# Moving one convolution tap and one join add per turn from VectorE to GpSimd in a windowed-attention kernel, with the weight pieces spread over twelve turns

## What was changed

From the second turn on, VectorE takes 14 taps and GpSimd 6; ScalarE keeps 5. GpSimd also adds VectorE's second chain to its own sum, so that VectorE has one join add in place of two. The first turn keeps the old shares. The 17 weight pieces are split 3 in turn 0, 1 in each of turns 1 to 10 and 4 in turn 11 (before: 2 a turn in turns 0 to 7, and 1 in turn 8). Three of the four staging buffers are others, so VectorE no longer waits for the pieces before it adds the first residual; the second residual is loaded after the last piece has been split. In turn 0 the negation of the bias table comes after the split of q instead of between the join adds.

```diff
-DVE_TAPS, POOL_TAPS = 15, 5
-TAPS_BY = {-1: 7, 0: 11, 1: DVE_TAPS}
+TAPS_BY = {-1: 7, 0: 11, 1: 15}, {-1: 6, 0: 10, 1: 14}
+POOL_TAPS = 5, 6
+PIECES_AT = [3] + [1] * (TURNS - 2) + [4]
...
+        self.joined = t > 0
+        self.conv_steps = self.dve_taps + (1 if self.joined else 2)
+        self.pool_order = [("own", 0), ("own", 1)]
+        for n in range(max(self.pool_taps - 2, ACT_TAPS)):
+            self.pool_order += [("act", n)] if n < ACT_TAPS else []
+            self.pool_order += [("own", n + 2)] if n + 2 < self.pool_taps else []
+        self.pool_order += [("vector", 0)] if self.joined else []
...
-        stage = [t[:, 0:PIECE] for t in (*z, r, sq)]
+        stage = [t[:, 0:PIECE] for t in (z[1], r, sq2, y[1])]
...
             def q_split(t):
 
-                done = t.t * CONV_STEPS + DVE_TAPS
+                done, rest = t.conv0() + t.dve_taps, conv[(t.dve_taps - 1) % 2][:, :]
                 dve.wait_ge(v_conv, done)
-                dve.tensor_tensor(q_total, q_total, conv[0][:, :], ALU.add).then_inc(v_conv, 1)
-                if t.t == 0:
-                    nb = nbias[:, :, :, :].rearrange("p a b c -> p (a b c)")
-                    dve.wait_ge(s_tab, 32)
-                    dve.tensor_scalar(nb, nb, -1.0, None, ALU.mult).then_inc(s_setv, 1)
-                dve.wait_ge(v_conv, done + 1)
-                dve.wait_ge(g_conv, (t.t + 1) * POOL_STEPS)
-                dve.tensor_tensor(q_total, q_total, conv_pool[:, :], ALU.add).then_inc(v_conv, 1)
-                dve.wait_ge(v_conv, done + 2)
+                if t.joined:
+                    dve.wait_ge(g_conv, t.pool_end())
+                    dve.tensor_tensor(q_total, rest, conv_pool[:, :], ALU.add).then_inc(v_conv, 1)
+                else:
+                    dve.tensor_tensor(q_total, q_total, rest, ALU.add).then_inc(v_conv, 1)
+                    dve.wait_ge(v_conv, done + 1)
+                    dve.wait_ge(g_conv, t.pool_end())
+                    dve.tensor_tensor(q_total, q_total, conv_pool[:, :], ALU.add).then_inc(v_conv, 1)
+                dve.wait_ge(v_conv, t.conv0() + t.conv_steps)
...
+                    elif kind == "vector":
+                        pool.wait_ge(v_conv, t.conv0() + t.dve_taps - 1)
+                        pool.wait_ge(g_conv, done + t.added_by("vector", 0) - 1)
+                        pool.tensor_tensor(conv_pool[:, :], conv_pool[:, :], conv[t.dve_taps % 2][:, :], ALU.add).then_inc(g_conv, 1)
...
                     if part == "add0":
-
-                        dve.wait_ge(g_split, len(pieces))
                         add_proj(0, 0)
...
-                for n in range(PER_TURN * t.t, min(PER_TURN * (t.t + 1), len(pieces))):
+                for n in range(sum(PIECES_AT[:t.t]), sum(PIECES_AT[:t.t + 1])):
                     split_piece(n)
```

More of the change, by code:

```diff
@@ L89 @@
 FIRST_STEP, LAST_STEP = Q_AT - UPT, UNITS + FEAT_LAG + 1
-DVE_TAPS, POOL_TAPS = 15, 5
-TAPS_BY = {-1: 7, 0: 11, 1: DVE_TAPS}
 ACT_TAPS_AT = (-2, -1, -1, 0, 1)
+ACT_TAPS = len(ACT_TAPS_AT)
+TAPS_BY = {-1: 7, 0: 11, 1: 15}, {-1: 6, 0: 10, 1: 14}
+POOL_TAPS = 5, 6
 Q_SPLIT_AT = 3
[L96 to L101, removed]
+PIECES_AT = [3] + [1] * (TURNS - 2) + [4]
 LN0 = UNITS - 8
@@ L123, in __init__, with added_by, conv0, pool0 @@
         self.last = self.head == HEADS - 1
+        self.taps_by, self.pool_taps = TAPS_BY[t > 0], POOL_TAPS[t > 0]
+        self.dve_taps = max(self.taps_by.values())
+        assert self.dve_taps + self.pool_taps + ACT_TAPS == TAPS
+        self.joined = t > 0
[5 more added lines that the diff above has]
+        self.pool_order += [("vector", 0)] if self.joined else []
+    def added_by(self, kind, n):
+        before = self.pool_order[:self.pool_order.index((kind, n)) + 1]
+        return sum(2 if k == "own" and m else 1 for k, m in before)
+    def conv0(self):
+        return sum(t.conv_steps for t in ALL_TURNS[:self.t])
+    def pool0(self):
+        return sum(t.added_by(*t.pool_order[-1]) for t in ALL_TURNS[:self.t])
+    def pool_end(self):
+        return self.pool0() + self.added_by(*self.pool_order[-1])
 ALL_TURNS = [Turn(t) for t in range(TURNS)]
-def added_by(kind, n):
-    before = POOL_ORDER[:POOL_ORDER.index((kind, n)) + 1]
-    return sum(1 if k == "act" or m == 0 else 2 for k, m in before)
 def front_of(step):
@@ L316, in build @@
                 pieces.append((src[:, c:c + PIECE], fl[0][:, c:c + PIECE], fl[1][:, c:c + PIECE]))
-        PER_TURN = -(-len(pieces) // (TURNS - 3))
+        assert sum(PIECES_AT) == len(pieces)
         @block.sync
@@ L392, in _ @@
             load_x(2, 0)
-            for n in range(PER_TURN):
+            for n in range(PIECES_AT[0]):
                 load_piece(n)
@@ L410, in _ @@
                     load_x(t.g, t.head + 1)
-                for n in range(PER_TURN * (t.t + 1), min(PER_TURN * (t.t + 2), len(pieces))):
+                for n in range(sum(PIECES_AT[:t.t + 1]), sum(PIECES_AT[:t.t + 2])):
                     load_piece(n)
@@ L414, in _ @@
                     residual(0)
-                    residual(1)
             store_last(2)
@@ L420, in _ @@
                 store_last(p)
+            await_(g_split, len(pieces))
+            residual(1)
             for c in range(NPAIRS + 1):
@@ L666, in copy_q @@
                 if t.t >= 1:
-                    act.wait_ge(g_conv, t.t * POOL_STEPS)
+                    act.wait_ge(g_conv, t.pool0())
                 act.activation(qpad[:, 2:2 + WR, 2:2 + WR], src, ACT.Identity, bias=col("bq", t.head)).then_inc(a_q, 1)
@@ L676, in tap_product @@
                 if n < 2 and t.t > 0:
-                    act.wait_ge(g_conv, t.t * POOL_STEPS)
+                    act.wait_ge(g_conv, t.pool0())
                 if n >= 2:
-                    act.wait_ge(g_conv, t.t * POOL_STEPS + added_by("act", n - 2))
+                    act.wait_ge(g_conv, t.pool0() + t.added_by("act", n - 2))
                 act.wait_ge(a_q, t.t + 1)
-                k = DVE_TAPS + POOL_TAPS + n
+                k = TAPS - ACT_TAPS + n
                 act.activation(win(tap_act[n % 2][:, :]), tap_of(k), ACT.Copy, scale=col("dw", t.head * TAPS + k)).then_inc(a_tap, 1)
@@ L816, in conv_taps @@
                     if k >= 2:
-                        dve.wait_ge(v_conv, t.t * CONV_STEPS + k - 1)
+                        dve.wait_ge(v_conv, t.conv0() + k - 1)
                     out, w = conv[k % 2][:, :], col("dw", t.head * TAPS + k)
@@ L823, in conv_taps @@
                     else:
-                        to = q_total if k == DVE_TAPS - 2 else out
+                        to = q_total if k == t.dve_taps - 2 and not t.joined else out
                         ins = dve.scalar_tensor_tensor(win(to), tap_in_psum(k), w, win(out), ALU.mult, ALU.add)
@@ L846, in q_split @@
                 dve.tensor_tensor(q_lo[:, :], q_total, q_hi[:, :].bitcast(F32), ALU.subtract).then_inc(v_qs, 1)
+                if t.t == 0:
+                    nb = nbias[:, :, :, :].rearrange("p a b c -> p (a b c)")
+                    dve.wait_ge(s_tab, 32)
+                    dve.tensor_scalar(nb, nb, -1.0, None, ALU.mult).then_inc(s_setv, 1)
             def k_split(t, n):
@@ L988, in _ @@
                     scale_attended((s - TURN_LAG) // 2)
-                if t and k in TAPS_BY:
-                    conv_taps(t, TAPS_BY.get(k - 1, 0), TAPS_BY[k])
+                if t and k in t.taps_by:
+                    conv_taps(t, t.taps_by.get(k - 1, 0), t.taps_by[k])
                 b, p = pair_of(s)
@@ L1029, in conv_taps @@
             def conv_taps(t):
-                done = t.t * POOL_STEPS
+                done = t.pool0()
                 pool.wait_ge(a_q, t.t + 1)
@@ L1035, in conv_taps @@
                 else:
-                    pool.wait_ge(v_conv, t.t * CONV_STEPS)
-                for kind, n in POOL_ORDER:
+                    pool.wait_ge(v_conv, t.conv0())
+                for kind, n in t.pool_order:
                     if kind == "own":
-                        k = DVE_TAPS + n
+                        k = t.dve_taps + n
                         out, w = tap if n else conv_pool, col("dw", t.head * TAPS + k)
@@ L1043, in conv_taps @@
                         if n:
-                            pool.wait_ge(g_conv, done + added_by("own", n) - 1)
+                            pool.wait_ge(g_conv, done + t.added_by("own", n) - 1)
                             pool.tensor_tensor(conv_pool[:, :], conv_pool[:, :], tap[:, :], ALU.add).then_inc(g_conv, 1)
+                    elif kind == "vector":
+                        pool.wait_ge(v_conv, t.conv0() + t.dve_taps - 1)
+                        pool.wait_ge(g_conv, done + t.added_by("vector", 0) - 1)
+                        pool.tensor_tensor(conv_pool[:, :], conv_pool[:, :], conv[t.dve_taps % 2][:, :], ALU.add).then_inc(g_conv, 1)
                     else:
                         pool.wait_ge(a_tap, t.t * ACT_TAPS + n + 1)
-                        pool.wait_ge(g_conv, done + added_by("act", n) - 1)
```

(1 more changed line is left out.)

## The program it belongs to

```python
for i in range(NH):                       # 4 heads, in order
    if i > 0:
        feat = feat + chunks[i]
    q, k, v = split(conv1x1(feat, Wqkv[i], bqkv[i]))
    q = depthwise_conv5x5(q, Wdw[i]) + bdw[i]        # 25 taps
    attn = softmax(q^T k * SCALE + bias[i])
    feat = v @ attn^T
    feats.append(feat)
src2 = conv1x1(relu(concat(feats)), Wproj, bproj)
x = layernorm(src + src2)
out = layernorm(x + fc2(gelu(fc1(x))))    # 256 -> 2048 -> 256
```

## The kernel as it stood

| | before |
|---|---|
| time, median of 3 runs | 532.98 us (532.85 to 533.92) |
| profiled execution, its own time | 533.09 us |
| span of the slowest core in the profile | 531.3 us (cores 528.7 to 531.3) |
| busy over the span | TensorE 482.0 us (91%), VectorE 336.9 (63%), ScalarE 312.3 (59%), GpSimd 306.6 (58%) |
| busy from 85 to 100 us, of 15 us | TensorE 13.11, VectorE 14.18, ScalarE 13.45, GpSimd 12.25 |
| VectorE, one tap (L826), one join add (L833) | 0.412 us, 0.365 us |
| VectorE's join add with GpSimd's sum (L840) | 12 times, first at 17.9 us, last at 173.8 us |
| GpSimd idle before the first norm's power (L1072) | 11.94 us, until VectorE's vcol (L954) |

### One profiled run, no edit

One profiled execution on the slowest core, in us unless ns is written; L12 is line 12 of the kernel. 1 busy time (PEld: TensorE's weight loads), 2 busy tenths in 40 slices (PEclk: granted clock), 3 DMA queues, 4 the chain that ended last, 5 costly groups with the idle time before them and its releaser, 6 DMA issues.

```text
span 531.3 us, 10118 instructions; the slowest of 8 cores (528.7 to 531.3 us)
## 1 busy us (share of the span) xinstructions
PE 482.0 (91%) x3324; PEld 462.0 (87%) x3324; DVE 336.9 (63%) x921; ACT 312.3 (59%) x693; POOL 306.6 (58%) x408
## 2 busy tenths in 40 slices
PE   5389888888789979999999999999999999999991
PEld 4278777777678879999999999999999999999991
DVE  7579999999899772245455454454764656634333
ACT  4378898888899764443543544454445445455540
POOL 5978888887555214554654654654646546465541
PEclk9679999999999999999999999999999999999996
DMA  8552444554223412010020020020110200000000
GB/s 195 149 156 71 126 124 113 125 130 105 70 70 87 121 42 87 1 31 1 2 86 1 0 88 1 1 88 1 48 41 1 78 2 25 2 2 27 1 27 22
DMA packets 21204, 31.24 MB, mean 59 GB/s; under 512 B 2622, under 2 KB 11966, under 8 KB 21152
## 3 DMA queue, kind: packets, MB, share of 16 engines
q1 hardware_dynamic: 21152, 30.60, 21.0%
HBM read 16.48 MB, written 6.89 MB: 44 GB/s over the span
## 4 chain that ended last, share of the span: by engine, by line
PE 71%; DVE 15%; DMA 4%; issue 3%; ACT 3%; POOL 3%; SPq 1%; DVEq 0%; ACTq 0%; POOLq 0%
PE bank L597 27%; PE bank L610 26%; DVE conv L826 5%; PE bank L548 4%; DVE nscore L868 3%; PE bank L515 3%; PE bank L485 2%; PE bank L574 2%; PE bank L447 2%; DMA q_stack<-q_lo 2%; PE bank L498 1%; PE bank L577 1%; ACT prob L714 1%; DMA vecs<-in_vec 1%; DVE x_in L892 1%
## 5 line engine op out<-in xcount | busy, mean ns | idle before, releaser
L1097 POOL TENSOR_TENSOR k_room<-x_in,h_hi 128x392 fp32r<-128x392 f32 (+2 forms) x144 | 148.5, 1031 | 146.5 <-ACT x_in L755 142.2
L752 ACT ACTIVATE h_hi<-bank,vecs 128x392 fp32r<-128x392 f32 (+2 forms) x144 | 80.4, 559 | 161.4 <-PE bank L597 161.2
L597 PE MATMUL bank<-z_hi,w1h 128*128 128x392 f32 (+2 forms) x288 | 95.6, 332 | 1.1 <-DVE z_lo L974 1.1
L597 PE MATMUL bank<-z_lo,w1h 128*128 128x392 f32 (+2 forms) x288 | 94.2, 327 | 0.0
L597 PE MATMUL bank<-z_hi,w1l 128*128 128x392 f32 (+2 forms) x288 | 94.0, 326 | 0.0
L610 PE MATMUL bank<-h_hi,w2h 128*128 128x392 f32 (+2 forms) x288 | 93.6, 325 | 0.0
L610 PE MATMUL bank<-k_room,w2h 128*128 128x392 f32 (+2 forms) x288 | 93.5, 325 | 0.0
L610 PE MATMUL bank<-h_hi,w2l 128*128 128x392 f32 (+2 forms) x288 | 93.4, 324 | 0.0
L755 ACT ACTIVATE x_in<-bank,vecs 128x392 f32<-128x392 f32 (+2 forms) x144 | 79.3, 551 | 0.0
L515 PE MATMUL bank<-vt,probt 98*98 98x98 f32 x576 | 62.4, 252 | 0.0
L714 ACT ACTIVATE prob<-nscore,nmax 98x196 f32<-98x196 f32 x144 | 57.8, 452 | 3.7 <-DVE nmax L868 3.0
(11 more groups left out here) (109 smaller groups left out, 876.2 us busy)
## 6 DMA issues: line engine op xcount, KB each, us to landing
x_in<-in_xa SPq DMA_DIRECT2D x12, 294.0 KB, 4.6
k_room<-k_all SPq DMA_DIRECT2D x24, 147.0 KB, 2.4
proj_in<-relu_d SPq DMA_DIRECT2D x9, 392.0 KB, 3.5
relu_d<-relu SPq DMA_DIRECT2D x18, 147.0 KB, 3.5
q_stack<-q_hi SPq DMA_DIRECT2D x24, 98.0 KB, 2.0
y<-in_xr SPq DMA_DIRECT2D x4, 392.0 KB, 5.1
out<-r SPq DMA_DIRECT2D x4, 392.0 KB, 2.6
y<-in_xr SPq DMA_DIRECT2D x4, 336.0 KB, 3.4
```

The lines of the kernel that those rows point to most:

```text
L597: mm = pe.matmul(hid[f % 2][:, 0:T], w[:, k, f * P:(f + 1) * P], x[:, k, :], start=n == 0, stop=n == 3 * KT - 1)
L752: act.activation(h_hi[:, b % HRING, 0:T], hid[f % 2][:, 0:T], ACT.Gelu, bias=col("b1", f)).then_inc(a_g, 1)
L1097: pool.tensor_tensor(h_lo[:, b % HRING, 0:T], h_f[b % 3][:, 0:T], h_hi[:, b % HRING, 0:T].bitcast(F32), ALU.subtract).then_inc(g_hl, 1)
```

## A guess before measuring

The prediction took a loop through GpSimd's chain as the bound: 3.69 + 10.82 + 0.05 = 14.56 us a turn. Ten turns put the last join 6.2 us later, partly absorbable in the tail: 538.8 us, range 535.5 to 541.0.

## On the chip

Slower: a run takes 2.6% more time than it did.

| | before | after |
|---|---|---|
| time, median of 4 runs each | 533.45 us (532.85 to 535.98) | 547.87 us (547.47 to 549.28) |
| ratio, 95% interval | | 1.0257 (1.023 to 1.0284) |
| span of the slowest core in the profile | 531.3 us | 546.3 us |
| first and last join add with GpSimd's sum, core 0 | 17.86 and 173.85 us | 16.88 and 186.04 us |
| steady turn, from join to join | 14.06 us | 14.89 us |

What follows compares the result with a forecast made beforehand.

Steps and rivals of the forecast that it cites:

- GpSimd had about 1.40 us of slack a turn and gets 1.91 us more, so VectorE's saving of 0.79 us ends as a wait at the join.: Steady attention turn: GpSimd's chain grows from 8.91 to 10.82 us, beyond its slack; VectorE waits over 1 us at the join.
- The loop outside GpSimd's chain takes 3.69 us and is left untouched, so the turn is 14.56 us.: From join add to GpSimd's next chain start: 3.69 + 10.82 + 0.05 = 14.56 us a turn, where it was 14.06.
- The second turn's chain starts at 23.5 us and its join comes at 34.4.: Start of attention: a third weight piece, 1.92 us more, delays turn 1's chain to 23.5; it ends at 34.4 us.
- The comparison with the kernel before: Turn 1: the old join was taken as 36.28 - 3.69 = 32.6 us, making the new one 1.8 us late.
- The last join comes at 180.0 us, 6.2 later than before.: End of attention: ten turns of 14.56 us put the last join near 180.0 instead of 173.8 us.
- The four pieces of the last turn fit into GpSimd's idle time, and a part of the rise may be absorbed in the tail.: After the last join: four pieces (7.7 us) fit GpSimd's 11.9 us idle; part of the 6.2 us may be absorbed.

## Afterwards

### Why the prediction had the cause right and the size wrong

The main cause of the 14.4 us is that the sixth tap makes GpSimd's convolution chain longer than the slack it had, on a loop that sets the length of every turn. With the join moved but the tap left on VectorE the kernel took 533.89 us (13.83 us a turn); with the tap moved as well it took 545.69 us (14.89 us a turn). Between those two kernels VectorE has 0.41 us less to do a turn and GpSimd 1.16 us more. Two cuts to the slower one show which engine counts: leaving out one of GpSimd's adds, 0.75 us of its chain, took 0.75 us off the turn (14.14 us, 535.33 us in all), and leaving out one of VectorE's taps, 0.41 us, took nothing (14.91 us, 547.41 us). The way the weight pieces are spread is the smaller part: alone it cost 4.1 us (538.64 us).

Step by step:

- **GpSimd had about 1.40 us of slack a turn and gets 1.91 us more, so VectorE's saving of 0.79 us ends as a wait at the join.** Right. VectorE waits 1.12 to 1.15 us there. Adding only 0.75 us of the 1.91 left no wait at the steady join and a turn shorter than before, which is what slack means.
- **The loop outside GpSimd's chain takes 3.69 us and is left untouched, so the turn is 14.56 us.** This step failed in one term. The turn was 14.89 us. The new join add reads both operands from SBUF, where the old one had one of them in PSUM, and GpSimd begins a weight piece just as its chain ends, so that both are on SBUF at once: 0.70 us in place of 0.37. With the pieces held back until the join was done, the add took 0.37 us, the turn 14.57 us, and the kernel 544.72 us in place of 547.87. The missed 0.33 us a turn is about 3 us in all. The Trainium skill states the mechanism in SBUF — State Buffer, section "Who interferes with whom": "A DVE instruction with two SBUF inputs contends with a GpSimd instruction that reads SBUF". The traces agree: 0.70 us beside a piece, 0.37 us without one, for the same instruction on the same tiles.
- **The second turn's chain starts at 23.5 us and its join comes at 34.4.** Right, measured 23.27 and 34.12. The comparison with the kernel before was off: its join was put at 32.6 by taking the steady 3.69 us back from the next start, while its trace has it at 31.03. That did not enter the sum, since the last joins were compared directly.
- **The last join comes at 180.0 us, 6.2 later than before.** It came at 186.04. Of the 6.0 us missed, 3.3 are the join adds (10 times 0.33), and 3.1 are single longer turns, mainly 16.13 and 15.40 us where the q operand landed late, with two turns of 15.2 us and one of 15.59, less 0.3 for the earlier start. The kernel before has late operands too, but its GpSimd chain had 1.40 us of slack; that this slack took some of them up was not tested.
- **The four pieces of the last turn fit into GpSimd's idle time, and a part of the rise may be absorbed in the tail.** This step failed outright: the stretch from the last join to the first product of the long phase grew from 22.83 to 27.04 us on the profiled core (25.1 in the median of eight). The split does fit, but the two parts of the change disturb the stretch in other ways. As the trace orders it, the pieces act by the queue: their loads go out just ahead of the store and read-back of the projection's input, whose split on GpSimd starts at 188.96, 2.92 us after the join, before 0.62. The longer chain acts by the late join: TensorE runs out of work (1.98 us idle before 187.82, busy 0.18 of the 2 us from 186 to 188, where the kernel before has 0.20 us of idle time) and its granted clock falls to 0.52 and 0.50 in the six microseconds after. The pieces also run beside VectorE's norm and hold up single instructions. Looking only at GpSimd's idle time missed all three.

Most of the longer stretch goes with the lower clock. Its length in us, with the cores sorted by their mean granted clock over it (1.00 is 2.4 GHz, the other level 1.2 GHz):

| kernel | clock 1.00 | 0.93 or 0.94 | 0.86 to 0.88 |
|---|---|---|---|
| before | 22.8 to 22.9 (8 cores) | | |
| join alone | 22.9 to 23.0 (8) | | |
| pieces alone | 24.0 to 24.8 (7) | 26.1 (1) | |
| taps and join, one GpSimd add left out | 22.3 to 22.9 (4) | 24.5 (4) | |
| taps and join | | 24.4 to 24.5 (4) | 25.6 to 25.9 (4) |
| the whole change | 23.0 (1) | 24.7 to 25.5 (4) | 25.7 to 27.0 (3) |

Within one kernel, the row with one add left out, a core with part of the stretch at the lower clock needs 1.6 us more or longer. At full clock the pieces alone add 1.1 to 2.0 us, but only 0.2 us on the one such core of the whole change, where the join comes late as well. Only kernels whose join comes late show it on several cores. A pause does not always bring it, since the changed kernel's core at 1.00 paused for 1.97 us as well. Nothing here moved the clock by itself, so this sorting of the cores is an argument and not a test of its own.

The changed kernel's queue and its effects (core 0):

```profile
177.06 2.02 SPq L354 DMA_DIRECT2D z<-in_w2t  x1
179.32 1.11 SPq L369 DMA_DIRECT2D relu_d<-relu  x2
...
184.17 0.34 SPq L361 DMA_DIRECT2D proj_in<-relu_d  x1
...
187.82 0.46 PE L508 MATMUL bank<-k_room,q_stack 128*98 128x392 f32 x1 [1.98 <-DVE nmax L895]
...
188.96 0.84 POOL L1092 TENSOR_SCALAR proj_hi<-proj_in 128x784 fp32r<-128x784 f32 x1 [3.03 <-DMA proj_in<-relu_d]
...
192.28 0.53 PE L571 MATMUL bank<-proj_in,wph 128*128 128x392 f32 x1
...
197.56 0.62 POOL L1085 TENSOR_SCALAR w2h<-z 128x512 fp32r<-128x512 f32 x1
197.62 0.97 DVE L968 TENSOR_TENSOR tsum<-y 128x392 f32<-128x392 f32 x1
```

The same in the kernel before:

```profile
170.85 0.34 SPq L340 DMA_DIRECT2D proj_in<-relu_d  x1
...
174.47 0.85 POOL L1063 TENSOR_SCALAR proj_hi<-proj_in 128x784 fp32r<-128x784 f32 x1 [1.43 <-DMA proj_in<-relu_d]
...
175.62 0.42 PE L485 MATMUL bank<-k_room,q_stack 128*98 128x392 f32 x1 [0.20 <-DVE nmax L868]
...
177.59 0.34 PE L548 MATMUL bank<-proj_in,wph 128*128 128x392 f32 x1
...
181.96 0.57 DVE L941 TENSOR_TENSOR tsum<-y 128x392 f32<-128x392 f32 x1
```

The projection's product takes 0.53 us at half clock and took 0.34, and the sum for the norm takes 0.97 us beside a piece and took 0.57. The costs of the two parts do not add in this stretch: with the taps and the join alone it was 25.1 us, with the pieces alone 24.5, together 25.1 (medians of eight cores).

Open is why some q operands land late, and why mostly in turns 7 to 10; the traces show it in every one of these kernels, on other cores each time. The intervals from turn 5's join to turn 6's and from turn 10's to the last are 15.17 to 15.21 us on all cores of the changed kernel, each on core 0 with 0.43 us of idle time inside GpSimd's own chain that the trace puts to no other engine. No experiment was made on either, nor on the order of the loads in SyncE's queue.

### What to carry to other kernels

Before moving work to a helper engine, measure its slack on the loop that closes through it (here the chain's end against the join's start, 1.40 us) and not its busy share: adding 0.75 us, within the slack, left a turn of 13.83 us, adding 1.91 us, beyond it, one of 14.89 us. The Trainium skill says in Perfetto Trace Analysis, section "Optimizing Scalar/DVE Operations", that offloading to GpSimd may make sense where VectorE is saturated, and that it might not help because the two share a port to SBUF. Here the steady turn gained 0.23 us within the slack (533.89 us in all, a difference within the noise) and lost 0.83 us beyond it, 0.33 us of that in the join add beside GpSimd's piece. Look also at what starts at the very moment a wait ends, since a piece of work placed right there doubled the join add, and, when work is moved to an idle stretch, at which transfers its loads stand ahead of and whether TensorE still has work while it waits: its clock fell to half after such a pause on seven of eight cores of the changed kernel.

### What the runs showed of the hardware that was not expected

- A VectorE add of two SBUF tiles of 128x196 took 0.37 us alone, 0.70 us when GpSimd's multiply on 128x512 had started 0.14 us earlier, and 0.92 us when GpSimd's multiply on 128x784 had started 0.13 us earlier (last turn of the kernel with taps and join alone, 184.00 us). It ended 0.22 and 0.21 us after GpSimd's instruction did, so the more of GpSimd's instruction was left at its start (0.48 and 0.71 us), the longer the delay (0.33 and 0.55 us).
- VectorE's cast of 128x392 at 199.07 us in the changed kernel took 0.88 us beside a piece, where the same cast took 0.36 us before: an instruction with a single SBUF input took longer as well.
- TensorE, in the kernel with taps and join alone, after two microseconds without a product (184 to 186 us), was granted 0.50 of its clock for almost six, though it was busy for nearly all of them. In the changed kernel one core with a pause of 1.97 us kept 1.00 throughout, another with 1.98 us fell to 0.50.
